# Attention and an FP4 linear layer in one kernel: inversion, shift split, transposes and value matmuls moved in the order of a head

## The edit

The inversion of the sums moves from key tile 6 to 4, the transposes (of the quantized tile and of the shift) from 10 to 12, the product from 12 to 13 and the sum from 13 to 14. POOL splits the next head's shift before `a_tile` and no longer behind it. The value matmuls run two key tiles behind the scores and `probs` has four buffers (`SLOTS` is 4) where it had two; the room for them comes from `f_xs`, whose values now go over `f_xn`. The copy of a head's values (`copy_values`) moves from key tile 0 of the next head to key tile 1.

```diff
@@ -68,7 +68,7 @@
 NPAR = 2 + 2 * NBLK
 POOL_STEPS = 15
 BANKS = 3
-INVERSE_T, TURN_T, PRODUCT_T, SUM_T = 6, 10, 12, 13
+INVERSE_T, TURN_T, PRODUCT_T, SUM_T = 4, 12, 13, 14
 
 
 def ring_plan():
@@ -169,7 +169,7 @@
         qop = sb("qop", [P, SLOTS, S], F16)
         kop = sb("kop", [P, SLOTS, S], F16)
         vop = sb("vop", [P, SLOTS, KB, VE])
-        probs = sb("probs", [P, 2, NJ, QC])
+        probs = sb("probs", [P, SLOTS, NJ, QC])
         maxes = sb("maxes", [P, 2, KB, 2])
         negmax = sb("negmax", [P, KB])
         shift_unit = sb("shift_unit", [P, KB])
@@ -187,7 +187,6 @@
         f_par = sb("f_par", [P, NPAR])
         f_xn = sb("f_xn", [P, D])
         f_xb = sb("f_xb", [P, D])
-        f_xs = sb("f_xs", [P, D])
         f_c2 = sb("f_c2", [P, D])
         f_c4 = sb("f_c4", [P, D])
         f_c6 = sb("f_c6", [P, D])
@@ -532,13 +531,13 @@
                 pool.tensor_scalar(f_xn[:], f_x[:, u % 2], f_par[:, 1:2], f_par[:, 0:1], ALU.add, ALU.mult
                                    ).then_inc(s_fp, 1)
                 pool.wait_ge(s_fp, st + 2)
-                pool.tensor_tensor(f_xs[:].rearrange(blocks, b=NBLK), f_xn[:].rearrange(blocks, b=NBLK),
+                pool.tensor_tensor(f_xn[:].rearrange(blocks, b=NBLK), f_xn[:].rearrange(blocks, b=NBLK),
                                    f_par[:, 2:2 + NBLK].unsqueeze(2).to_broadcast(wide), ALU.mult).then_inc(s_fp, 1)
                 pool.wait_ge(s_fp, st + 3)
                 pool.sem_inc(s_go, 1)
-                pool.tensor_scalar(f_c2[:], f_xs[:], 2.0, -2.0, ALU.min, ALU.max).then_inc(s_fp, 1)
-                pool.tensor_scalar(f_c4[:], f_xs[:], 4.0, -4.0, ALU.min, ALU.max).then_inc(s_fp, 1)
-                pool.tensor_scalar(f_c6[:], f_xs[:], FP4_MAX, -FP4_MAX, ALU.min, ALU.max).then_inc(s_fp, 1)
+                pool.tensor_scalar(f_c2[:], f_xn[:], 2.0, -2.0, ALU.min, ALU.max).then_inc(s_fp, 1)
+                pool.tensor_scalar(f_c4[:], f_xn[:], 4.0, -4.0, ALU.min, ALU.max).then_inc(s_fp, 1)
+                pool.tensor_scalar(f_c6[:], f_xn[:], FP4_MAX, -FP4_MAX, ALU.min, ALU.max).then_inc(s_fp, 1)
                 pool.wait_ge(s_fp, st + 6)
                 pool.tensor_tensor(f_c6[:], f_c6[:], f_c4[:], ALU.subtract).then_inc(s_fp, 1)
                 pool.wait_ge(s_fp, st + 7)
@@ -558,6 +557,8 @@
                                    f_par[:, 2 + NBLK:NPAR].unsqueeze(2).to_broadcast(wide), ALU.mult).then_inc(s_fp, 1)
                 pool.wait_ge(s_xe, g)
                 pool.tensor_tensor(f_xb[:], f_x[:, u % 2], bias_b[:], ALU.add).then_inc(s_fp, 1)
+                if not (last and u == SLOTS - 1):
+                    split_shift(g + 1)
                 if finish:
                     pool.wait_ge(s_al, 3 * 16 * (g - H + 1))
                     pool.wait_ge(s_xm, g)
@@ -572,8 +573,6 @@
                     pool.wait_ge(s_te, 6 * 16)
                     pool.tensor_tensor(a_tail[P // 2:P - HD, 1], a_tail[P // 2:P - HD, 1], inv_tail[P // 2:P - HD, 1],
                                        ALU.mult).then_inc(s_ta, 1)
-                if not (last and u == SLOTS - 1):
-                    split_shift(g + 1)
 
             all_heads(head)(pool)
 
@@ -660,9 +659,9 @@
 
 
                         act.wait_ge(s_sc, n + NJ * t + j + 1)
-                        act.activation(probs[:, t % 2, j], ps_s[:, RING["score", t, j][0]], ACT.Exp,
+                        act.activation(probs[:, t % SLOTS, j], ps_s[:, RING["score", t, j][0]], ACT.Exp,
                                        scale=SCALE).then_inc(s_pr, 1)
-                        if t == 0 and j == 1 and not (isinstance(g, int) and g == 0):
+                        if t == 1 and j == 1 and not (isinstance(g, int) and g == 0):
                             copy_values(g)
                         if t == TURN_T and j == 1:
                             act.wait_ge(s_x1, g + 2)
@@ -765,7 +764,7 @@
                     pe.wait_ge(s_pr, n + NJ * t + NJ + PROBS_BASE)
                 cols = slice(half * QC // 2, (half + 1) * QC // 2)
                 for j in range(NJ):
-                    mm = pe.matmul(ps_o[32 * j:32 * j + VE, cols], vop[:, s, t], probs[:, t % 2, j, cols],
+                    mm = pe.matmul(ps_o[32 * j:32 * j + VE, cols], vop[:, s, t], probs[:, t % SLOTS, j, cols],
                                    start=(t == 0 and half == 0), stop=(t == KB - 1), skip_group_check=True)
                 if t == KB - 1 and half == 1:
                     mm.then_inc(s_pv, 1)
@@ -820,13 +819,14 @@
                             mm.then_inc(s_xm, 1)
                     if t == PRODUCT_T + 1 and finish:
                         project(1).then_inc(s_xm, 1)
-                    if t == 1:
+                    if t == 2:
                         pe.wait_ge(s_or, g)
-                    if t:
-                        values(n, t - 1, u, 0)
+                    if t >= 2:
+                        values(n, t - 2, u, 0)
                     elif not (isinstance(g, int) and g == 0):
-                        values(n - NJ * KB, KB - 1, (u - 1) % SLOTS, 0)
-                        values(n - NJ * KB, KB - 1, (u - 1) % SLOTS, 1)
+                        values(n - NJ * KB, KB - 2 + t, (u - 1) % SLOTS, 0)
+                        if t == 1:
+                            values(n - NJ * KB, KB - 1, (u - 1) % SLOTS, 1)
                     scores(t, 2)
                     maxima(t, 1, 0)
                     scores(t, 3)
@@ -834,12 +834,15 @@
                     if t == PRODUCT_T and finish:
                         pe.wait_ge(s_an, g - H + 2)
                         project(0)
-                    if t:
-                        values(n, t - 1, u, 1)
+                    if t >= 2:
+                        values(n, t - 2, u, 1)
+                    elif t == 0 and not (isinstance(g, int) and g == 0):
+                        values(n - NJ * KB, KB - 2, (u - 1) % SLOTS, 1)
 
             all_heads(head)(pe)
-            for half in range(2):
-                values(NJ * KB * (NG - 1), KB - 1, SLOTS - 1, half)
+            for t in range(KB - 2, KB):
+                for half in range(2):
+                    values(NJ * KB * (NG - 1), t, SLOTS - 1, half)
 
             pe.wait_ge(s_ta, 3)
             pe.wait_ge(s_pr, NJ * KB * NG + PROBS_BASE)
```

## The computation

```python
xn = layernorm(x)                                  # x: [4, 2048, 256] f32
q, k, v = xn @ w_q.T, xn @ w_k.T, xn @ w_v.T       # 16 heads of 16
weights = softmax(q @ k.T * 16 ** -0.5)            # per head, 2048 x 2048
attn = (weights @ v) @ w_o.T
# FP4 linear layer: blocks of 32 values share a scale (power of two times exp2(0.5 tanh(4 delta)))
x_q = scale * fp4_round(clip(xn / scale, -6, 6))
w_q4 = the same for weight, with delta_w
out = x + attn + x_q @ w_q4.T + bias
```

## Where the time went without the edit

| what | value |
|---|---|
| time, median of 3 runs | 3076.1 us (3075.66 to 3076.57) |
| profiled execution, its own time | 3087.35 us |
| span of its trace | 3085.6 us |
| mean granted TensorE clock | 0.925 of full speed |
| PE busy | 2867.7 us (93%) |
| DVE busy | 2557.8 us (83%) |
| ACT busy | 2361.6 us (77%) |
| POOL busy | 731.3 us (24%) |
| longest single wait of PE for `shift_parts`, from 400 to 2950 us | 10.8 us |

### Its profile

One profiled execution on the slowest core, in us unless ns is written; L12 is line 12 of the kernel. 1 busy time (PEld: TensorE's weight loads), 2 busy tenths in 40 slices (PEclk: granted clock), 3 DMA queues, 4 the chain that ended last, 5 costly groups with the idle time before them and its releaser, 6 DMA issues.

```text
span 3085.6 us, 76422 instructions
## 1 busy us (share of the span) xinstructions
PE 2867.7 (93%) x26052; PEld 839.2 (27%) x26052; DVE 2557.8 (83%) x2634; ACT 2361.6 (77%) x4424; POOL 731.3 (24%) x1218
## 2 busy tenths in 40 slices
PE   7998999999999999998989999999999999899798
PEld 4641222222222222222222222222222222222223
DVE  7769999999988788888878989798888888788631
ACT  3324999899988788877878888788887787788663
POOL 1002222222221222222122212222122212212310
PEclk9987999999999899989999999899999999899876
DMA  5770111111111111111111111111111111111201
GB/s 183 218 226 4 36 37 37 37 37 36 37 38 47 36 39 43 44 33 42 47 34 40 43 47 45 31 45 44 45 41 34 43 44 34 39 46 43 54 21 37
DMA packets 169100, 159.59 MB, mean 52 GB/s; under 512 B 43483, under 2 KB 143195, under 8 KB 168279
## 3 DMA queue, kind: packets, MB, share of 16 engines
q1 hardware_dynamic: 168759, 154.88, 17.5%
HBM read 102.89 MB, written 51.23 MB: 50 GB/s over the span
## 4 chain that ended last, share of the span: by engine, by line
issue 56%; PE 25%; POOL 12%; DVE 3%; ACT 1%; POOLq 1%; SPq 1%; DMA 0%; ACTq 0%; DVEq 0%
PE ps_o L768 10%; PE ps_s L782 9%; PE ps_s L715 3%; DVE maxes L1027 2%; POOL f_c L549 2%; PE ps_m L723 1%; POOL f_c L554 1%; POOL f_c L543 1%; POOL f_c L545 1%; POOL f_c L552 1%; POOL f_xs L535 1%; ACT probs L663 1%; POOL f_qs L557 1%; POOL f_xn L532 1%; PE ps_m L741 1%
## 5 line engine op out<-in xcount | busy, mean ns | idle before, releaser
L1027 DVE TENSOR_REDUCE maxes<-ps_m 128x1 f32<-128x1024 f32 x2048 | 2371.2, 1213 | 340.8 <-PE ps_m L741 330.5
L663 ACT ACTIVATE probs<-ps_s 128x512 f32<-128x512 f32 x4096 | 2217.2, 596 | 377.3 <-PE ps_s L782 327.7
L768 PE MATMUL ps_o<-probs,vop 128*32 128x256 f32 x16384 | 1375.2, 412 | 6.0 <-ACT probs L663 1.9
L782 PE MATMUL ps_s<-qop,kop 50*128 50x512 f16 x4096 | 1329.5, 402 | 48.2 <-issue 31.2
L741 PE MATMUL ps_m<-kop,qop 48*128 48x512 f16 x4096 | 1328.3, 401 | 15.2 <-DVE maxes L1027 11.1
L768 PEld LDWEIGHTS ps_o<-probs,vop 128*32 128x32 f32 x16384 | 339.6, 111 | 823.5 <-issue 499.8
L782 PEld LDWEIGHTS ps_s<-qop,kop 50*128 50x128 f16 x4096 | 267.8, 95 | 990.7 <-ACT probs L663 827.0
L564 POOL TENSOR_TENSOR a_tile<-a_raw,a_inv 128x256 f32<-128x256 f32 x48 | 34.7, 722 | 1366.6 <-DMA a_inv<-inverses 1366.6
L741 PEld LDWEIGHTS ps_m<-kop,qop 48*128 48x128 f16 x4096 | 265.6, 95 | 89.8 <-DVE maxes L1027 84.2
L509 POOL TENSOR_SCALAR shift_unit<-negmax 128x16 f32<-128x16 f32 x64 | 13.0, 203 | 641.5 <-DVE negmax L1032 641.5
L650 ACT ACTIVATE shift_rows<-ps_s 32x128 f16<-32x128 f16 x64 | 17.0, 265 | 163.9 <-PE ps_s L749 163.9
(11 more groups left out here) (108 smaller groups left out, 1029.9 us busy)
## 6 DMA issues: line engine op xcount, KB each, us to landing
qop<-parts SPq DMA_DIRECT2D x384, 64.0 KB, 2.2
kop<-parts SPq DMA_DIRECT2D x384, 64.0 KB, 2.2
parts<-split SPq DMA_DIRECT2D x64, 256.0 KB, 3.3
values<-vbuf SPq DMA_DIRECT2D x16, 1024.0 KB, 5.9
vop<-values SPq DMA_DIRECT2D x64, 256.0 KB, 2.7
x_in<-x SPq DMA_DIRECT2D x16, 512.0 KB, 6.5
f_x<-x SPq DMA_DIRECT2D x64, 128.0 KB, 2.0
attn<-o_raw SPq DMA_DIRECT2D x252, 32.0 KB, 1.6
```

Of the source, the lines that this page charges most:

```text
L663: act.activation(probs[:, t % 2, j], ps_s[:, RING["score", t, j][0]], ACT.Exp, scale=SCALE).then_inc(s_pr, 1)
L768: mm = pe.matmul(ps_o[32 * j:32 * j + VE, cols], vop[:, s, t], probs[:, t % 2, j, cols], start=(t == 0 and half == 0), stop=(t == KB - 1), ...
L782: pe.matmul(ps_s[:, RING["score", t, j][0]], kop[0:KS, u, t * P:(t + 1) * P], qop[0:KS, u, j * QC:(j + 1) * QC], start=True, stop=True).th ...
L1027: dve.tensor_reduce(maxes[:, par, tile, p:p + 1], ps_m[:, p], AX.XY, ALU.max).then_inc(s_mx, 1)
```

## Measured

Run time went down by 7.5%.

The changed kernel takes 2846.05 us (median of 4, 2843.0 to 2847.95), the kernel before 3076.34 us (median of 4) on the same chip: ratio 0.9247, 95% interval 0.9231 to 0.9263. The profiled execution took 2843.0 us, its span is 2841.2 us, its mean granted clock 0.978 (0.925 before).

What follows compares the result with a forecast made beforehand. TensorE and VectorE were taken as full where nothing stalls; finishing heads falling from 45.2 to 39.8 us save 5.4 us x 47 = 254 us, less 27 us left in the last head: 3076 - 227 = 2849 us, between 2800 and 2920.

Steps and rivals of the forecast that it cites:

- The cause: Finishing heads: shift split on POOL behind a_tile waits for the inverses' DMA, so the transpose at key tile 10 waits 117.0 us.
- its safety margin: Projection at key tile 13, inversion two tiles earlier: some 9 us of slack against a mean stall of 2.4 us.
- 2.4 us of hole: In each finishing head, the wait of the shift's transpose at key tile 10, 117.0 us in all.
- the other 3 us: In each finishing head, loss put down to the low clock behind each hole, expected to go with the stalls.
- mean of 45.2 us a head: Time of a finishing head before the change, (3048.5 - 925.3) / 47, against 38.3 us for a head finishing no tile.
- The head without holes: A finishing head without stalls: 38.3 + 1.4 us of projection = 39.8 us, saving 5.4 us x 47 = 254 us.
- The term that was missed: Last head, without row maxima to keep TensorE busy, likely stays at a low clock: 27 us of the gain left out.
- Values two tiles behind, priced at nothing: Value matmuls two key tiles behind cost or gain nothing, since TensorE is full where nothing stalls.
- The strongest way to the other side: VectorE waits at key tile 4 for the sums' DMA, holding TensorE in all 63 heads: 3200 us; chance of slower 0.04.

## Afterwards

### Why the prediction was right, and where some of its terms missed

**The cause.** The prediction said that the finishing heads lose their time where the transposes wait for the shift, since POOL splits it only after the inverses' DMA has landed (`a_tile`, which needs them, stands ahead of the split). That holds, and it is the main cause of the gain. TensorE's wait for `shift_parts` went from 117.0 us to 0.0 with the change. The kernel before with nothing but the split moved ahead of `a_tile` took 2848.28 us against 3087.75 us, ratio 0.9221 (0.9197 to 0.9244), as good as the whole change (0.9247, 0.9231 to 0.9263). And with the inversion moved the other way, from key tile 6 to 8, that same wait grew by 220.9 us and the median time by 212 us.

**Which part of the change did it.** The prediction leaned on the new order on POOL and took the moved key tiles for its safety margin. The runs show that they aren't margin but a second, full cure. The four key tiles alone, with the old order on POOL, took 2855.04 us (ratio 0.9251, 0.9229 to 0.9274); the inversion at key tile 4 alone took 2856.88 us (0.9235, 0.9208 to 0.9262); the changed kernel with the split put back behind `a_tile` took 2853.59 us (0.9248, 0.9228 to 0.9268). The gains don't add up: a mean wait of 117.0 / 47 = 2.5 us a head can be taken away only once, and each edit moves one end of it by more than that in nearly every head (10.3 us of waits in 5 places stay with the inversion at key tile 4 alone).

**What a hole costs.** A hole is a stretch in which TensorE stands still. The prediction charged each finishing head with 2.4 us of hole and put "the other 3 us" down to the low clock behind it. Its mean of 45.2 us a head holds the last head with its 67 us; the 46 heads ahead of that one, from finished tile to finished tile, went from 44.7 to 40.25 us each, by 4.45 us. Of that, 2.1 us a head are busy time of TensorE for the same matmuls (1896.26 to 1797.98 us in all), and 2.3 us are idle time. So about 2 us are left for the clock, not 3. The trace before shows them: these windows span the first microseconds behind a hole and a quiet stretch of another head (busy times, then the clock).

```profile
1499.50:1506.00 6.50, 5.93 (x41) 1.15 (x45) 2.45 (x2) 2.96 (x7) 5.54 (x12) 0.52 0.02 4
1518.00:1535.00 17.00, 16.64 (x182) 4.42 (x180) 16.89 (x17) 16.52 (x31) 0.00 (x0) 1.00 0.24 73
```

A granted clock of 0.52 is the lower of the two levels, 1.2 GHz. At it, VectorE started its row maxima at 1502.25, 1504.22 and 1506.04 us, 1.97 and 1.82 us apart, against 17.31 / 15 = 1.15 us in the quiet stretch: two such steps cost 1.5 us.

The 2 us are a mean, and not every hole brings them. Three heads of the kernel before at either clock, with the same number of recorded matmuls:

```profile
1995.40:2119.10 123.70, 116.26 (x1193) 32.98 (x1191) 112.25 (x107) 107.01 (x202) 33.60 (x57) 1.00 0.16 44
1469.30:1602.60 133.30, 124.54 (x1193) 33.88 (x1191) 112.86 (x107) 106.97 (x202) 33.58 (x57) 0.92 0.14 41
```

The first three have holes of 1.4 to 2.5 us, 6.2 us in all, and kept the full clock; the others have 2.0 to 2.9 us, 7.6 us in all, and paid 8.3 us of slower matmuls besides. The two ranges overlap, so the length of a hole alone doesn't tell whether the clock falls; what does was not tried. The Trainium skill, "TensorE: Matmul & The Clock Gate", section "HAM oscillation — how this bites in real kernels", describes a loop in which a DMA wait in each turn sends the clock down and every next turn starts cold; the trace agrees for most heads, with 0.93 as the mean clock of the 46 heads before and 0.99 after, and not for heads like the three above. That longer holes add little to the penalty is what the inversion at key tile 8 shows: holes 4.7 us longer on average raised TensorE's busy time over the 46 heads only from 1896 to 1916 us.

**The head without holes.** The prediction put a finishing head without holes at 39.8 us, the plain head plus the projection. The 46 heads measured 40.25 us on average, which is 21 us of gain that did not come. The trace after shows why: most heads take 39.0 us, less than forecast, every fourth one 43.6 to 45.5 us, and one near the end, with a wait of 6.2 us, 48.1 us. In every fourth one TensorE waits 2.7 to 3.2 us in front of a score matmul, at a turn of the loop over four heads, and the profile shows no releaser ("issue"). A head of each kind, and these waits over the 46 heads (in all, times, longest):

```profile
998.08:1037.08 39.00, 38.73 (x399) 11.80 (x397) 37.21 (x36) 35.29 (x68) 11.22 (x19) 1.00 0.16 46
1037.08:1080.72 43.64, 40.20 (x399) 12.03 (x397) 37.64 (x36) 35.39 (x68) 11.23 (x19) 0.96 0.16 42
...
PE ps_s L781 <- issue: 35.2, 11, 6.2
```

At 39.0 us each the 46 heads would take 1794 us; the 57.6 us on top are mostly these holes and the slower matmuls behind them. The kernel before has them too (28.4 us in 10 places), so they are no effect of the change. The heads that finish no tile, from which the 39.8 us were built, have one such hole in 15 heads.

**The term that was missed.** The prediction left 27 us of the gain out for the last head, because without row maxima it would be likely to stay at a low clock. In the trace after it didn't. The last head took 67.0 us at 0.50 before and 38.2 us at 1.00 after, 28.8 us gained. Too little work to hold the clock up is refuted as the reason: the same 336 recorded matmuls hold 1.00 if they begin at 1.00. This miss and the one before nearly cancel, which is why the forecast of 2849 us lies 3 us from the measured 2846.05. That closeness is luck, the more so as the two profiled executions differ by 244.4 us and the medians by 230.3.

**Values two tiles behind, priced at nothing.** The kernel before with the lag and its four buffers alone took 3104.82 us against 3087.75, ratio 1.0059 (1.0037 to 1.008): no gain, and a small loss. The wait for the shift grows from 117.0 to 135.1 us in its trace, which fits sums that leave a tile later, though that trace is of the shortest of its five executions (3063.94 us). In the changed kernel, in the head looked at, `a_tile` is ready 7.9 us before it is wanted, so a tile of delay should meet no wait; no run took the lag alone out of the changed kernel.

**The strongest way to the other side** that the prediction named, VectorE standing at key tile 4 for the DMA of the sums, did not happen: in the trace after, the inversion at 1494.66 us starts with no idle time before it, and of all 63 inversions only that of the last head waits for the sums (12.2 us, where it was 18.1), when no row maxima are left.

### What to carry to other kernels

Look for an in-order engine on which a cheap, early operation stands behind one that waits for a long chain (here 0.9 us of splitting behind a round trip of the sums through DRAM): its consumers inherit the wait, and the profile names the cheap operation. Price a repeated hole in TensorE by its length plus the slow matmuls that may follow it; here 117 us of waiting were worth about 205 us over 46 heads, and the last head's 28.8 us besides. Before several cures for one wait are put in together, try each alone: the wait pays only once, and the simplest here was one number (the inversion at key tile 4) or one moved call.

### What the runs showed of the hardware

TensorE can stay at the lower clock for a whole head while the profile calls it fully busy. In the last head, which has scores and values but no row maxima, the kernel before ran 67.00 of 67.00 us busy at 0.50, and the one with the inversion at key tile 8 did the same (67.00 of 67.00 us at 0.50). The changed kernel ran the same instructions in 38.20 us at 1.00. Before, that head was entered behind a hole of 2.67 us in the head ahead of it (it ended at 2966 us, after the last row maxima), and the clock did not come back: it was 0.52 from 2966 to 2981 us and 0.50 through the last head. Row maxima beside the matmuls aren't needed for it to come back. In the trace with the value lag alone TensorE stood 2.26 us at the same place, 2977.9 us there, with no maxima left either; the clock was 0.53 from 2978 to 2988 us and 1.00 from 2988 us on, and the last head took 38.2 us. The kernel without the lag has the same matmuls there in another order, so whether the order or chance decides is open. The windows of the kernel before (the first line) and of the lag alone (the other two):

```profile
2966.00:2981.00 15.00, 14.83 (x71) 3.68 (x71) 0.00 (x0) 7.02 (x14) 9.23 (x15) 0.52 0.00 1
...
2978.00:2988.00 10.00, 10.00 (x56) 2.34 (x57) 0.00 (x0) 4.88 (x10) 9.01 (x14) 0.53 0.00 1
2988.00:2991.00 3.00, 3.00 (x20) 1.02 (x22) 0.11 (x1) 2.04 (x4) 0.00 (x0) 1.00 0.00 0
```

The execution with the lag alone took 3063.94 us and the four others of the same kernel 3103.89 to 3105.03; they left no trace, so it is likely but not shown that their last head ran at the lower clock. A share of 100% busy is thus no sign of full speed; the granted clock of the stretch has to be read beside it.
